# Attention's output projection on high and low parts, and x1 rows kept in DRAM during attention

**Profile.** How to read it: one execution, slowest core, us unless ns; L and a number is a source line. 1 busy time by engine, 2 the same in 40 slices (tenths; PEclk the granted TensorE clock), 3 DMA queues, 4 the chain that set the end, 5 groups by cost and what they waited for, 6 DMA issues and landing times. The chain is left out here.

```text
span 927.0 us, 18156 instructions
## 1 busy us (share of the span) xinstructions
PE 852.9 (92%) x5811; PEld 714.1 (77%) x5818; DVE 686.5 (74%) x1582; ACT 459.3 (50%) x1007; POOL 598.9 (65%) x777
## 2 busy tenths in 40 slices
PE   2989999999999999999999999997899888899980
PEld 1767888888888888888888888886776667799970
DVE  5769788798888887887988888874475667555546
ACT  0625554555545554545555455454344655366643
POOL 3068787877877878878778788783071377244432
PEclk9999999999999999999999999999999998999996
DMA  9850202012022021020220220602620012244453
GB/s 318 284 168 8 57 7 64 15 47 63 0 63 57 6 63 46 17 63 2 61 63 0 63 57 6 148 17 79 166 91 1 24 52 75 81 117 126 121 176 136
DMA packets 56942, 69.63 MB, mean 75 GB/s; under 512 B 5686, under 2 KB 51430, under 8 KB 56006
## 3 DMA queue, kind: packets, MB, share of 16 engines
q1 hardware_dynamic: 50054, 58.23, 22.4%
q0 software_dynamic: 3472, 9.35, 2.7%
q10 hardware_dynamic: 3376, 1.54, 0.6%
HBM read 37.61 MB, written 31.50 MB: 75 GB/s over the span
## 5 line engine op out<-in xcount | busy, mean ns | idle before, releaser
L630 PE MATMUL psum<-w_split,x_parts 128*128 128x512 f32 x1152 | 297.3, 403 | 2.4 <-PEq L197 2.4
L630 PEld LDWEIGHTS psum<-w_split,x_parts 128*128 128x128 f32 x1152 | 209.5, 190 | 40.9 <-issue 2.5
L888 POOL TENSOR_TENSOR arena<-arena,rot_s 128x256 f32<-128x256 f32 x128 | 157.7, 1252 | 68.8 <-issue 35.8
L764 ACT ACTIVATE arena<-arena 128x1024 f32<-128x1024 f32 x64 | 68.0, 1063 | 126.4 <-DVE arena L848 126.4
L899 POOL TENSOR_TENSOR stats<-stats 128x8 f32<-128x8 f32 x64 | 123.1, 1924 | 5.0
L903 POOL TENSOR_TENSOR arena<-arena,stats 128x1024 f32<-128x1024 f32 x64 | 122.2, 1910 | 5.0
L661 PE MATMUL psum<-wo,arena 128*128 128x256 f32 x512 | 122.3, 382 | 1.4 <-ACT arena L759 1.4
L744 ACT ACTIVATE arena<-psum 64x128 f32<-64x128 f32 x256 | 69.2, 270 | 69.6 <-PE psum L678 67.2
L661 PEld LDWEIGHTS psum<-wo,arena 128*128 128x128 f32 x512 | 93.1, 192 | 12.0 <-ACT arena L759 1.8
L853 DVE TENSOR_TENSOR arena<-arena,rot_c 128x1024 f32<-128x1024 f32 x64 | 78.4, 1226 | 8.4
L791 DVE TENSOR_REDUCE stats<-arena 128x8 f32<-128x1024 f32 x64 | 77.6, 1213 | 0.0
(11 more groups left out here) (271 smaller groups left out, 1685.2 us busy)
## 6 DMA issues: line engine op xcount, KB each, us to landing
routed_rows<-wds_raw SPq DMA_DIRECT2D x17, 1032.0 KB, 7.3
arena<-routed_rows SPq DMA_DIRECT2D x39, 129.0 KB
arena<-y_rows SPq DMA_DIRECT2D x8, 512.0 KB, 4.6
x<-in_x SPq DMA_DIRECT2D x1, 2048.0 KB, 9.1
wo<-in_Wo SPq DMA_DIRECT2D x1, 2048.0 KB, 16.1
arena<-in_Wq SPq DMA_DIRECT2D x1, 2048.0 KB, 20.7
arena<-in_Wlk SPq DMA_DIRECT2D x1, 2048.0 KB, 17.3
arena<-in_Wlv SPq DMA_DIRECT2D x1, 2048.0 KB, 7.5
```

What stands on the lines that cost most here:

```text
L630: last = nc.tensor.matmul(bank[:, :], xs[:, k, :], w_split[:, i, part, k, g * GW:(g + 1) * GW], start=n == 0, stop=n == 5)
L764: nc.scalar.activation(squares, qk_b, ACT.Square).then_inc(squared, 1)
L888: last = nc.gpsimd.tensor_tensor(halves(part[:, i]), halves(src[:, i, :, 0:ROT])[:, :, ::-1, :], mem["rot_s"][:, i, :].rearrange("p (a b) ...
```

**Starting point.**

| what | value |
|---|---|
| median of 3 runs | 928.78 us (924.97 to 929.61) |
| profiled execution | 928.95 us, span 927.0 us |
| TensorE matmul busy | 852.9 us, 92% of the span |
| VectorE busy | 686.5 us, 74% |
| GpSimd busy | 598.9 us, 65% |
| ScalarE busy | 459.3 us, 50% |
| granted clock of TensorE, mean | 0.979 |
| HBM read and written | 37.61 MB and 31.50 MB |

**Task.**

```python
# attention: 16 heads of 128, RMSNorm and rotary positions on q and k
merged = 0.5 * (ctx_c + ctx_l)      # compressed (4 entries and a sink) and local attention
out = merged.transpose(0, 2, 1, 3).reshape(B, S, NH * HD) @ Wo + bo
x = layernorm(x + out)              # x1
# mixing: retention of x1 (queries) over a context (keys and values), group norm, gate
x = layernorm(x + (relu(x @ wg_w) * Y) @ wo_w)
# feed-forward: 8 experts, the best 2 of each token, and a shared one
x = layernorm(x + routed_out + shared_out)
```

**Change tried.** Wo is split in the first tile into a high and a low part, a quarter per step: ScalarE copies the high part, VectorE subtracts it. In each step ScalarE's copy of the context out of PSUM now gives the high part, and VectorE subtracts that from PSUM for the low part. TensorE then runs three float32r products per head in place of one fp32 product. The turn of the queries, and the next use of their PSUM bank, wait for the VectorE subtraction; keys are turned and copied ahead of the queries. To make room, the raw Wo and x share SBUF with the parts; normalized rows go to DRAM after each tile, and mixing loads them back in four quarters. Mixing also loads Wh and the gate's weight itself, and the second half of `cw` is stored at the end of the prologue.

```diff
 ...
-            prologue(nc, a, scratch, mem, banks)
-            attention(nc, a, scratch, mem, banks)
+            with nc.sbuf_tensor("wo_raw", [P, NH, D], F32, side="right") as wo, \
+                    nc.sbuf_tensor("x_block", [P, TILES * D], F32, side="right") as x_block:
+                mem["wo"], mem["x1_flat"] = wo, x_block[:, :]
+                prologue(nc, a, scratch, mem, banks)
+            with nc.sbuf_tensor("wo_parts", [P, 2, NH, D], F32R, side="right") as wo_parts, \
+                    nc.sbuf_tensor("ctx_parts", [P, 2, GW], F32R, side="right") as ctx_parts:
+                mem["wo_parts"], mem["ctx_parts"] = wo_parts, ctx_parts
+                attention(nc, a, scratch, mem, banks)
+            for name, shape in (("wo", [P, NH, D]), ("x1_row", [P, TILES, XD]), ("wh", [P, RH, HD]), ("wg", [P, KD, D])):
+                mem[name] = ctx.enter_context(nc.sbuf_tensor(name, shape, F32, side="right"))
 ...
# attention, sync
+            def keep(t):
+
+                wait(sp, x1_ready, t)
+                dst = mem["x1_rows"][t - 1] if isinstance(t, int) else mem["x1_rows"][bass.ds(t - 1, 1)][0]
+                sp.dma_start(dst, h_sb).then_inc(x1_stored, 16)
 ...
# attention, tensor
                         wait(pe, normed, s - 1)
-                        wait(pe, ctx_copied, s - 3)
                         wait(pe, kT_copied, s - 2)
                         src = rot[g % 2]
-                        for j in range(G):
-                            last = nc.tensor.transpose(bank_t0[:, j * P:(j + 1) * P], src[:, j * HD:(j + 1) * HD], ident[:, :])
-                        last.then_inc(q_turned, 1)
                         for j in range(G):
                             last = nc.tensor.transpose(bank_t1[:, j * P:(j + 1) * P],
                                                        src[:, GW + j * HD:GW + (j + 1) * HD], ident[:, :])
                         last.then_inc(k_turned, 1)
+                        wait(pe, ctx_split, s - 3)
+                        for j in range(G):
+                            last = nc.tensor.transpose(bank_t0[:, j * P:(j + 1) * P], src[:, j * HD:(j + 1) * HD], ident[:, :])
+                        last.then_inc(q_turned, 1)
                     if has(s0, g, 4):
 
-                        wait(pe, ctx_copied, s - 3)
+                        wait(pe, ctx_split, s - 3)
+                        if isinstance(t, int) and t == 1:
+                            pe.wait_ge(wo_split, g + 1)
 ...
                         for j in range(G):
-                            nc.tensor.matmul(bank_o[:, 0:D], ctxT[:, j * P:(j + 1) * P], wo[:, g * G + j, :],
-                                             start=g == 0 and j == 0, stop=False)
+                            for m, (c, w) in enumerate(((ctx_hi, wo_hi), (ctx_hi, wo_lo), (ctx_lo, wo_hi))):
+                                nc.tensor.matmul(bank_o[:, 0:D], c[:, j * P:(j + 1) * P], w[:, g * G + j, :],
+                                                 start=g == 0 and j == 0 and m == 0, stop=False)
 ...
# attention, scalar
-                        nc.scalar.activation(ctxT, bank_t0[:, :], ACT.Copy, scale=0.5).then_inc(ctx_copied, 1)
+                        nc.scalar.activation(ctx_hi, bank_t0[:, :], ACT.Copy, scale=0.5).then_inc(ctx_copied, 1)
 ...
+                        if isinstance(t, int) and t == 0:
+
+                            if g == 0:
+                                act.wait_ge(mem["cw_stored"], 16 * 2 * NC)
+                            nc.scalar.activation(wo_hi[:, g * G:(g + 1) * G, :], wo[:, g * G:(g + 1) * G, :],
+                                                 ACT.Copy).then_inc(wo_high, 1)
 ...
# attention, vector: after the softmax of the step, ahead of the key bias
+                    if has(s0, g, 3):
+
+                        wait(dve, ctx_copied, s - 2)
+                        nc.vector.scalar_tensor_tensor(out=ctx_lo, in0=bank_t0[:, :], scalar=0.5, in1=ctx_hi.bitcast(F32),
+                                                       op0=ALU.mult, op1=ALU.subtract).then_inc(ctx_split, 1)
 ...
-                        dst = x1[:, t - 1, :] if isinstance(t, int) else x1[:, bass.ds(t - 1, 1), :].squeeze(1)
-                        nc.vector.tensor_scalar(dst, h_sb, mv[:, 0:1], rstd, ALU.subtract, ALU.mult).then_inc(x1_ready, 1)
+                        nc.vector.tensor_scalar(h_sb, h_sb, mv[:, 0:1], rstd, ALU.subtract, ALU.mult).then_inc(x1_ready, 1)
 ...
# mixing, sync
+            sp.dma_start(wh[:, :, :], a["Wh"].rearrange("h d e -> d h e")).then_inc(wh_loaded, 16)
             load(1, RING - 1)
-            load(RING, RING)
+            for q in range(TILES // RING):
+                if q == TILES // RING - 1:
+                    sp.wait_ge(mem["x1_stored"], 16 * TILES)
+                sp.dma_start(x1[:, q * RING:(q + 1) * RING, :],
+                             mem["x1_rows"][q * RING:(q + 1) * RING].rearrange("t p d -> p t d")).then_inc(x1_loaded[q], 16)
+                if q == 0:
+                    load(RING, RING)
+            sp.dma_start(mem["wg"][:, :, :], a["wg_w"].rearrange("(k p) n -> p k n", p=P)).then_inc(wg_loaded, 16)
             down(0, NE)
 ...
# mixing, tensor
+                    if t % RING == 0:
+                        pe.wait_ge(x1_loaded[t // RING], 16)
                     for k in range(KD):
                         nc.tensor.transpose(b_xg[i][:, k * P:(k + 1) * P], x1[:, t, k * P:(k + 1) * P], ident[:, :])
```

More of the change, by code:

```diff
@@ L53 @@
 GN_EPS = 1e-3
-KEPT0 = 9728
+KEPT0 = 9600
 ARENA = KEPT0 + 2848
@@ L107, in program @@
             "w_split": sb("w_split", [P, 3, 2, KD, NH * HD], F32R),
-            "wo": sb("wo", [P, NH, D]),
-            "x1_row": sb("x1", [P, TILES, XD]),
             "arena": sb("arena", [P, ARENA]),
@@ L112, in program @@
             "gram": sb("gram", [P, RH, HD]),
-            "wh": sb("wh", [P, RH, HD]),
-            "wg": sb("wg", [P, KD, D]),
             "ident": sb("ident", [P, P]),
@@ L127, in program @@
         y_rows = nc.dram_tensor("y_rows", (2 * TOK + ROWS, D), F32, kind="Internal").ap()
-        mem["x1"] = mem["x1_row"][:, :, 0:D]
-        mem["x1_flat"] = mem["x1_row"][:, :, :].rearrange("p t d -> p (t d)")[:, 0:TILES * D]
+        mem["x1_rows"] = nc.dram_tensor("x1_rows", (TILES, P, D), F32, kind="Internal").ap()
         psum = ctx.enter_context(nc.psum_tensor("psum", [P, 8 * 512], F32))
@@ L141, in program @@
         mem["cw_stored"] = ctx.enter_context(nc.semaphore("cw_stored"))
-        mem["wg_loaded"] = ctx.enter_context(nc.semaphore("wg_loaded"))
+        mem["x1_stored"] = ctx.enter_context(nc.semaphore("x1_stored"))
         mem["ctx_loaded"] = ctx.enter_context(nc.semaphore("ctx_loaded"))
@@ L147, in program @@
             mem["qk_bias"] = qk_bias
-            prologue(nc, a, scratch, mem, banks)
-            attention(nc, a, scratch, mem, banks)
+            with nc.sbuf_tensor("wo_raw", [P, NH, D], F32, side="right") as wo, \
[8 more added lines that the diff above has]
+                mem[name] = ctx.enter_context(nc.sbuf_tensor(name, shape, F32, side="right"))
+            mem["x1"] = mem["x1_row"][:, :, 0:D]
             mixing(nc, a, mem, psum)
@@ L194, in prologue @@
     x_t = first_ctx(mem)
-    whT = mem["wg"][:, 0, :].rearrange("p (h d) -> p h d", h=RH)
+    whT = late[:, 0:256].rearrange("p (h d) -> p h d", h=RH)
     with ExitStack() as ctx:
@@ L249, in _ @@
             store_cw(sp, scratch, mem, 0)
+            sp.wait_ge(cw_by_act, 5)
+            sp.wait_ge(cw_by_dve, 3)
+            store_cw(sp, scratch, mem, 1)
         @block.scalar
@@ L267, in _ @@
                                  ACT.Copy).then_inc(gram_copied, 1)
-            act.dma_start(mem["wh"][:, :, :], a["Wh"].rearrange("h d e -> d h e")).then_inc(mem["wg_loaded"], 16)
-            act.dma_start(mem["wg"][:, :, :], a["wg_w"].rearrange("(k p) n -> p k n", p=P)).then_inc(mem["wg_loaded"], 16)
             act.wait_ge(w_logits, 1)
@@ L506, in attention @@
     v_sb = [carve(GW) for _ in range(ST)]
-    ctxT = carve(GW)
     shifted = heads(carve(G * NK), G)
@@ L521, in attention @@
     sinkT = carve(P)
-    w_split, wo, x1, ident = mem["w_split"], mem["wo"], mem["x1"], mem["ident"]
+    w_split, ident = mem["w_split"], mem["ident"]
+    wo, wo_hi, wo_lo = mem["wo"], mem["wo_parts"][:, 0], mem["wo_parts"][:, 1]
+    ctx_hi, ctx_lo = mem["ctx_parts"][:, 0], mem["ctx_parts"][:, 1]
     x_hi, x_lo = mem["x_parts"][:, 0], mem["x_parts"][:, 1]
@@ L555, in attention @@
         zeroed, sinks_placed = sem("zeroed"), mem["sinks_placed"]
+        wo_high, wo_split, ctx_split, x1_stored = sem("wo_high"), sem("wo_split"), sem("ctx_split"), mem["x1_stored"]
         bias_loaded = mem["bias_loaded"]
@@ L599, in clear @@
                 sp.dma_start(at(rows_of, t), nothing).then_inc(mem["cleared"], 16)
-            store_cw(sp, scratch, mem, 1)
             tokens(1)
@@ L609, in _ @@
                 rest(t)
+                keep(t)
                 clear(t)
@@ L613, in _ @@
```

(22 more changed lines are left out.)

**After the run.** New time over old: 1.0366, so slower.

The kernel became slower: 961.95 us (median of 4 runs, 957.91 to 966.19) against 929.19 us (median of 4, 924.97 to 933.05), a ratio of 1.0366 with a 95% interval of 1.0335 to 1.0396. The profiled execution took 960.79 us, with a span of 958.4 us.

What follows compares the result with a forecast made beforehand. TensorE was taken to bound the attention loop, at about 9.2 us per step over 64 steps. From 928.8 us, 10 us of saving came off and 6 us (4 mixing, 2 splitting Wo) were added: about 924 us, range 908 to 942 us.

Steps and rivals of the forecast that it cites:

- TensorE saves 0.31 us per step: Attention loop: twelve passes on rounded parts take 1.42 us, not 1.73 us; 20 us saved over 64 steps.
- TensorE sets the pace: Attention loop: TensorE is busy nearly all of 300 to 400 us, VectorE for 85.27 us of the 100.
- half the saving remains: Attention loop: stalls from VectorE, uneven over a tile's four steps, eat about half of 20 us; 10 us remain.
- the slower case: Attention loop: VectorE becomes pacemaker, step 9.3 us instead of 9.2; with mixing's late start 940 us; slower by over 0.5%: 0.31.
- 4 us more: Mixing: reading x1 and Wh back behind a context load, with down weights queued behind x1, adds an estimated 4 us.
- only the second tile waited for DMA, 1.17 us: Mixing in the kernel before: the forecast's base for DMA waits, one wait of 1.17 us.
- 2 us for splitting Wo: First tile of attention: splitting Wo into its parts adds an estimated 2 us.
- the sum: Whole kernel: 928.8 us, less 10 in the loop, plus 6 outside it, gives about 924 us.

**Why the prediction was wrong.**

The forecast was 924 us with a range up to 942; the kernel takes 961.95 us. The main cause is the new VectorE work on the low part of the context: with that subtraction and TensorE's wait for it left out, and as many TensorE passes, the kernel took 940.71 us, 21.2 us less by the medians and 18.3 us by the profiled spans (11.55 us in 14 tiles of the loop, 4.96 us in the drain of its last steps, 2.81 us in mixing, the last mostly by filler products that vary from run to run). That is still 13 us more than the kernel before. The next is the return of x1 from DRAM, which cost 9.7 us when it alone was added to the kernel before (937.30 against 927.57 us).

- "TensorE saves 0.31 us per step": the direction was right, the size was not. Twelve passes took 1.51 us, not 1.42, so the saving was 0.22 us per step, 14 us over 64 steps rather than 20.
- "TensorE sets the pace", and so half the saving remains: this is the step that failed in the loop, where 10 us less were forecast and 14 of 16 tiles took 6.78 us more. It held for three steps of a tile, which together took 0.67 us less. In the first step of a tile VectorE also normalizes x1 and splits the next tokens, works without a break, and releases ScalarE's square and query copy so late that TensorE waited 0.36 us even before. There that chain sets the pace. Without the subtraction and with the shorter passes that wait was 1.07 us, and a tile gained 0.34 us of a possible 0.88. With the subtraction TensorE also started the turn of the queries 1.04 us after that of the keys in place of 0.44, and waited 1.10 us before the scores; the step took 10.27 us against 9.12, and a tile 37.07 us against 36.59 before. Averages over 100 us, 85 us for VectorE, hid that step. The forecast knew that VectorE is uneven over a tile, but priced it by a guess.
- How it acts in the loop: through VectorE's order, not through TensorE's wait. With an operation of the same length in the same place, for whose result nothing on TensorE waited, 14 tiles took 519.13 us, as with the change (519.04 us); without the operation 507.49 us. By its size this is the slower case that the forecast named, a step of 9.3 us in place of 9.2: 519.04 / 56 = 9.27 us.
- "4 us more" for mixing: mis-sized. The stage took 13.57 us more. The base was read short: "only the second tile waited for DMA, 1.17 us" left out a second wait of 2.12 us for a later context load, 3.3 us in all. With the round trip of x1 alone added to the kernel before, mixing took 9.45 us more: a wait of 4.24 us for the first rows, one of 4.35 us for a context load queued behind 2 MB of x1, and slower products after each wait. Of the other 4.1 us, 1.5 us is a longer first wait (5.72 us, with Wh's load now ahead; no run parted that load), and 2.3 us is the run of filler products that keep TensorE busy ahead of mixing, 5.50 us long where it was 3.24. They ran at a mean granted clock of 0.57 in place of 1.00, behind the waits of the drain. With Wo's low part left out, and the drain as long (36.78 us), they took 3.24 us again, so these 2.3 us vary from run to run.
- "2 us for splitting Wo": mis-sized. By the last products with Wo for the first tile the kernel was 6.96 us late. Leaving out Wo's low part brought back 3.41 us; each VectorE subtraction of 1.2 to 1.6 us had also waited 1.25 to 1.57 us for ScalarE's copy. ScalarE's four copies of Wo, 1.05 us each, are left for the rest; no run tested them, so that cause stays open.
- Missing from the sum: the drain, the last steps of attention, 3.73 us. There TensorE has no projections to fill its waits, and waited 2.09 and 1.41 us for the subtraction, where the kernel before waited 0.72 and 0.69 us for ScalarE's copy; after the second of these waits twelve passes took 2.93 us in place of 1.70, at a granted clock of 0.50. Without TensorE waiting for the subtraction the drain took 31.43 us against 36.21. The rows of the kernel after, from these waits to the filler products, and then the filler products of the kernel before:

```profile
657.61 1.70 PE L679 MATMUL psum<-wo_parts,ctx_parts 128*128 128x256 f32 x12 [2.09 <-DVE ctx_parts L873]
...
663.47 2.93 PE L679 MATMUL psum<-wo_parts,ctx_parts 128*128 128x256 f32 x12 [1.41 <-DVE ctx_parts L873]
...
668.33 5.50 PE L478 MATMUL psum<-identb 128*128 128x128 bf16 x55
```

```profile
650.80 3.24 PE L473 MATMUL psum<-identb 128*128 128x128 bf16 x55
```

The slower case of 940 us had the loop's size right, and the other three stages about 19 us too cheap. It blamed VectorE's load over the whole loop, where one step of four showed the loss.

**What to carry to other kernels.**

Before counting an engine's shorter work as time saved, find the step of the period in which it already waits, however little: there another engine sets the pace, and that step's saving turns into a longer wait. New work on that other engine is charged at its place in the order, here 0.68 us ahead of the operation that starts the longest chain, not by its share of an average. A buffer sent to DRAM for room costs little on the way out and most at the stage boundary on the way back, where nothing else is ready to run.

**What the runs showed of the hardware.**

- A VectorE multiply of two SBUF operands, 128x256, took 0.42 us in the kernel before with no GpSimd operation beside it:

```profile
113.19 0.42 DVE L837 TENSOR_TENSOR arena<-arena,stats 128x256 f32<-128x256 f32 x1
```

  In the kernel after it took 1.80 us when GpSimd's 1.90 us multiply (128.64 to 130.54 us) had started first; it ended at 130.82 us, 0.28 us behind GpSimd. This adds 1.4 us to just the step that stalls, before as after (1.80 us there too). The Trainium skill, "SBUF — State Buffer", section "SBUF: two separate sides", says that a VectorE operation with two SBUF inputs and a GpSimd operation that reads SBUF contend for a port pair held for the whole instruction; the trace agrees in that VectorE's operation outlasts GpSimd's, by these times, though the 0.28 us behind it are less than the 0.42 us of the whole operation.
- A wait of TensorE can cost more than its length. With x1 sent through DRAM in the kernel before, after 4.24 us of waiting four products with `gram` took 1.06 us, and 0.61 us from the third tile on. The granted clock was 0.51 from 658.40 to 663.80 us, behind the wait (about the lower level, 1.2 GHz), and 1.00 from 664 to 675 us (2.4 GHz); the mean of the stage was 0.87 against 1.00. In the change's own mixing it was 0.80. The 1.10 us waits of the loop left no such trace: its mean was 1.00.
